# Two-layer attention with an adjacency matrix: folded query and key weights, and mixing feature-major for four row tiles at once

### Which function is being tuned?

```python
def layer(x, adj, wq, bq, wk, bk, wv, bv, scale):
    q = x @ wq.T + bq
    k = x @ wk.T + bk
    v = x @ wv.T + bv
    att = softmax(q @ k.T * scale, axis=-1)
    att = att + adj
    return relu(att @ v)

h = layer(x, adj, wq0, bq0, wk0, bk0, wv0, bv0, 1 / 16) + (x @ wres.T + bres)
h = layer(h, adj, wq1, bq1, wk1, bk1, wv1, bv1, 1 / 16) + h
out = layernorm(x + h)
```

### What was edited?

The query and key weights of a layer are folded on the chip into one matrix, so that scores are (x M + bias) times x, and x itself, split in two parts, stands in for the keys; what the biases add is a bias of the queries and one term for each row, which goes into the bias of the exponential. Queries and the residual are made for 512 rows at once. Mixing starts after the first four tiles of a layer: blocks of four row tiles are transposed side by side into one bank, and the values become the stationary operand, so the mixed result is feature-major (256 features by 512 rows). Layer 1 then needs no transposes of its input; the final result is transposed back before the normalization. The adjacency rows have eight buffers and are loaded four at a time. All loops are unrolled with constant waits. The core of the diff:

```diff
+            def turn_weights(layer):
+                pe.wait_ge(qk_loaded[layer], 2 * DMA)
+                for w in range(2):
+                    for cc in range(CC):
+                        for ic in range(CC):
+                            ins = nc.tensor.transpose(nat_ps(layer, w)[:, cc, ic * P:(ic + 1) * P],
+                                                      qk_raw[:, layer, w, ic, cc * P:(cc + 1) * P], ident[:])
+                    ins.then_inc(w_turned, 1)
+
+            def fold(layer):
+                ps = fold_ps(layer)
+                pe.wait_ge(nat_lo, 3 * layer + 3)
+                for ic in range(CC):
+                    for i, (a, b) in enumerate(PARTS):
+                        for cc in range(CC):
+                            ins = nc.tensor.matmul(ps[:, ic, 0:WIDE], q_nat[:, a, cc, ic * P:(ic + 1) * P],
+                                                   k_nat[:, b, cc, :], start=(i == 0 and cc == 0),
+                                                   stop=(i == 2 and cc == CC - 1))
+                    ins.then_inc(folded, 1)
...
-            def scores(layer, t, par, after_bank=None):
-                            ins = nc.tensor.matmul(scores_ps[:, j, :], q_hl[:, par, a, cc, :],
-                                                   k_hl[:, b, cc, j * BANK:(j + 1) * BANK],
-                                                   start=(i == 0 and cc == 0), stop=(i == 2 and cc == CC - 1))
+            def queries(gg, pair):
+                            ins = nc.tensor.matmul(pair[:, jc, :], m_hl[:, layer, a, ic, jc * P:(jc + 1) * P],
+                                                   x_hl[:, b, ic, at], start=(i == 0 and ic == 0),
+                                                   stop=(i == 2 and ic == CC - 1))
+            def score(n, c):
+                gg, par, t = n // GROUP, n // GROUP % 2, n % GROUP
+                if c == 0:
+                    pe.wait_ge(q_lo, 2 * gg + 2)
+                    if n:
+                        pe.wait_ge(exped, n)
...
+                        ins = nc.tensor.matmul(psum[:, c, :], q_hl[:, par, a, jc, t * P:(t + 1) * P],
+                                               x_hl[:, b, jc, c * BANK:(c + 1) * BANK],
+                                               start=(i == 0 and jc == 0), stop=(i == 2 and jc == CC - 1))
...
-            def mix_round(n, par, j):
-                        ins = nc.tensor.matmul(mixed_ps, mixT[:, par, a, bt, :],
-                                               v_hl[:, b, bt * D:(bt + 1) * D],
-                                               start=(bt == 0 and i == 0), stop=(bt == TILES - 1 and i == 2))
+            def turn(jj):
+                gg, j = jj // BLOCKS, jj % BLOCKS
+                pe.wait_ge(combined, (gg * GROUP + GROUP - 1) * CHUNKS + j // QUARTER + 1)
+                if jj >= 2:
+                    pe.wait_ge(mix_lo, jj - 1)
+                for k in range(GROUP):
+                    ins = nc.tensor.transpose(turned_ps(jj)[:, k * P:(k + 1) * P],
+                                              mix[:, (gg * GROUP + k) % SLOTS, j * P:(j + 1) * P], ident[:])
+                ins.then_inc(turned, 1)
+
+            def mix_block(jj):
...
+                for b in range(2):
+                    pe.wait_ge(mix_lo, jj + 1) if b else pe.wait_ge(mix_hi, jj + 1)
+                    for cc in range(CC):
+                        for a in range(2 - b):
+                            ins = nc.tensor.matmul(z_ps[:, cc, :], v_hl[:, a, j, cc * P:(cc + 1) * P],
+                                                   ring[:, jj % RING, b], start=(j == 0 and b == 0 and a == 0),
+                                                   stop=(j == BLOCKS - 1 and b == 1))
+                ins.then_inc(mixed, 1)
...
+            def tile(layer, t):
...
+                score(n, 3)
+                if t >= GROUP and late:
+                    turn(j0 + 1)
+                if t >= GROUP:
+                    turn(j0 + 2)
+                    mix_block(j0)
+                    turn(j0 + 3)
+                    mix_block(j0 + 1)
+                    mix_block(j0 + 2)
+                    mix_block(j0 + 3)
...
+            for batch in range(2, LAYERS * GROUPS):
+                sp.wait_ge(turned, BLOCKS * (batch - 1))
+                for k in range(GROUP):
+                    load_adj(batch * GROUP + k)
```

More of the change, by code:

```diff
@@ L41 @@
 Q_SCALE = D ** -0.5
[L43 to L48, removed]
+WIDE = D + 2
 PARTS = ((0, 0), (1, 0), (0, 1))
-WK, WQ, WV, WRES = range(4)
 def two_layer_attention(nc, x, xT, adj, weights, cols, rows, ident_in, out):
@@ L90, in two_layer_attention @@
+        var_eps = sb("var_eps", [P, GROUP])
+        inv_std = sb("inv_std", [P, GROUP])
         minus_half = sb("minus_half", [P, 1])
         eps = sb("eps", [P, 1])
[L95 to L99, removed]
-        psum = ctx.enter_context(nc.psum_tensor("psum", [P, 8, BANK], F32))
@@ L102, in two_layer_attention @@
[L102 to L119, removed]
@@ new lines, in nat_ps, with fold_ps @@
+        def nat_ps(layer, w):
+            bank = psum[:, w, :] if layer == 0 else second_pair[:, w, :]
+            return bank.rearrange("p (c n) -> p c n", c=CC)
+        def fold_ps(layer):
+            return psum[:, 2:4] if layer == 0 else first_pair
+        ident_loaded, cols_loaded, bv_loaded = sem("ident_loaded"), sem("cols_loaded"), sem("bv_loaded")
+        qk_loaded = [sem(f"qk_loaded{i}") for i in range(LAYERS)]
+        wv_loaded = [sem(f"wv_loaded{i}") for i in range(LAYERS)]
+        wres_loaded = sem("wres_loaded")
@@ L145, in two_layer_attention @@
-        consts_made = sem("consts_made")
-        normed = sem("normed")
-        stored = [sem(f"stored{i}") for i in range(2)]
+        eps_added, std_made, normed = sem("eps_added"), sem("std_made"), sem("normed")
         block = ctx.enter_context(nc.Block())
[L151 to L166, removed]
+        weight_view = "(c p) n -> p c n"
@@ L183, in _ @@
[L183 to L202, removed]
+            def load_qk(layer):
+                for w in range(2):
+                    sp.dma_start(qk_raw[:, layer, w], weights[layer][1 - w].rearrange(weight_view, p=P))\
+                        .then_inc(qk_loaded[layer], DMA)
@@ new lines, in _ @@
+            sp.dma_start(ident[:], ident_in).then_inc(ident_loaded, DMA)
+            load_qk(0)
+            load_x(0)
+            sp.dma_start(wres_raw, weights[0][3].rearrange(weight_view, p=P)).then_inc(wres_loaded, DMA)
+            load_x(1)
+            load_wv(0)
+            load_x(2)
+            load_x(3)
+            load_wv(1)
+            load_qk(1)
+            for n in range(4):
+                load_adj(n)
+            sp.wait_ge(wres_lo, 1)
+            sp.wait_ge(wv_lo, 2)
+            sp.wait_ge(row_const_made, 2)
@@ L205, in _ @@
+            for g in range(1, GROUPS):
+                for pair in range(2):
+                    store(g, pair)
+                if g + 1 < GROUPS:
+                    load_rows(g + 1)
+            for pair in range(2):
+                sp.wait_ge(stored[pair], DMA * GROUPS)
         @block.gpsimd
         def _(pool):
-            pool.dma_start(b_col[:], cols).then_inc(b_loaded, DMA)
-            for i, b in enumerate(rows):
-                pool.dma_start(b_row[:, i], b.partition_broadcast(P)).then_inc(b_loaded, DMA)
@@ L210, in _ @@
-            pool.dma_start(ident[:], ident_in).then_inc(b_loaded, DMA)
+            for i, b in enumerate((rows[0], rows[2])):
+                pool.dma_start(bv_row[:, i], b.partition_broadcast(P)).then_inc(bv_loaded, DMA)
             pool.memset(minus_half[:], -0.5).then_inc(consts_made, 1)
             pool.memset(eps[:], EPS).then_inc(consts_made, 1)
[L214 to L219, removed]
@@ L405, in _ @@
[L405 to L414 removed]
+                    act.wait_ge(q_made, 2 * gg + cc + 1)
@@ new lines, in tile @@
+            def tile(layer, t):
+                n = layer * TILES + t
+                j0 = layer * BLOCKS * GROUPS + (t - GROUP) * QUARTER
+                if t % GROUP == GROUP - 1 and t + 1 < TILES and not (layer and t == GROUP - 1):
+                    keep_q(n // GROUP + 1, second_pair if n == GROUP - 1 else first_pair)
+                if t >= GROUP:
+                    for k in range(3):
+                        keep_hi(j0 + k)
+                softmax(n)
+                if t >= GROUP:
+                    keep_hi(j0 + 3)
@@ new lines, in _ @@
+            act.dma_start(b_col[:], cols).then_inc(cols_loaded, DMA)
+            with nc.allow_non_contiguous_dma(reason="256 words of a bias, feature by partition"):
+                act.dma_start(bres_col[:], rows[1].rearrange("(c p) -> p c", p=P)).then_inc(cols_loaded, DMA)
+            turn_to_nat(0)
+            split_x(0)
+            act.wait_ge(wres_loaded, DMA)
+            nc.scalar.activation(wres_hl[:, 0], wres_raw, ACT.Copy).then_inc(wres_hi, 1)
+            keep_fold(0)
+            split_x(1)
@@ new lines, in _ @@
```

(284 more changed lines are left out.)

888 lines of the change are left out of this document (376 added, 512 removed).

### What did one profiled run look like?

The page is one execution under the profiler, slowest core; times in us unless marked ns, Lnnn a source line. Parts: engine busy times, 40 slices in busy tenths (PEclk is TensorE's granted clock), DMA queues, the critical chain, the costliest instruction groups (busy, mean ns, idle before and its releaser), DMA issues.

```text
span 521.9 us, 9440 instructions
## 1 busy us (share of the span) xinstructions
PE 504.7 (97%) x3520; PEld 469.4 (90%) x3520; DVE 360.7 (69%) x680; ACT 207.9 (40%) x360; POOL 57.7 (11%) x91
## 2 busy tenths in 40 slices
PE   4999989999999999999999997999999999999995
PEld 4999979999999999999999996999999999999995
DVE  3765786777666666667634779777777777777773
ACT  3872223334333333334446734333333333333340
POOL 2002220000000000000000134011111111111121
PEclk9999999999999999999999999999999999999999
DMA  6600005222222222222220000422222223222201
GB/s 196 242 1 2 0 3 201 100 82 82 82 80 80 80 80 80 80 80 82 82 82 1 1 1 10 172 102 102 102 102 100 100 100 100 100 100 102 102 21 41
DMA packets 13531, 42.53 MB, mean 81 GB/s; under 512 B 1360, under 2 KB 9296, under 8 KB 9408
## 3 DMA queue, kind: packets, MB, share of 16 engines
q1 hardware_dynamic: 7872, 36.70, 19.4%
q10 hardware_dynamic: 5424, 4.98, 3.1%
q0 software_dynamic: 208, 0.46, 0.4%
HBM read 40.05 MB, written 2.10 MB: 81 GB/s over the span
## 4 chain that ended last, share of the span: by engine, by line
PE 90%; DVE 6%; DMA 1%; issue 1%; ACT 1%; SPq 0%; POOL 0%; DVEq 0%; POOLq 0%
PE psum L706 34%; PE psum L677 30%; PE psum L693 10%; PE psum L622 9%; PE psum L633 6%; DVE mix L509 3%; DMA mix<-wq0T 1%; DVE chunk_max L493 1%; DVE mixT L514 1%; PE psum L717 1%; ACT probs L346 0%; DVE y L531 0%; DVE y_norm L455 0%; DVE y_norm L548 0%; ACT mixT L318 0%
## 5 line engine op out<-in xcount | busy, mean ns | idle before, releaser
L706 PE MATMUL psum<-v_hl,mixT 128*128 128x256 f32 x1536 | 213.1, 289 | 1.3 <-DVE y L531 1.3
L706 PEld LDWEIGHTS psum<-v_hl,mixT 128*128 128x128 f32 x1536 | 191.0, 190 | 1.9 <-issue 1.0
L677 PE MATMUL psum<-k_hl,q_hl 128*128 128x512 f32 x768 | 181.9, 391 | 0.0
L318 ACT ACTIVATE mixT<-psum 128x512 fp32r<-128x512 f32 x128 | 76.3, 598 | 240.1 <-PE psum L693 233.6
L677 PEld LDWEIGHTS psum<-k_hl,q_hl 128*128 128x128 f32 x768 | 141.7, 188 | 27.8
L514 DVE TENSOR_TENSOR mixT<-psum,mixT 128x512 fp32r<-128x512 f32 x128 | 87.8, 687 | 71.2 <-ACT mixT L318 71.2
L493 DVE TENSOR_REDUCE chunk_max<-psum 128x1 f32<-128x512 f32 x128 | 88.0, 690 | 37.1 <-PE psum L677 36.0
L509 DVE SCALAR_TENSOR_TENSOR mix<-probs,inv_sum,mix 128x512 f32<-128x512 f32 x128 | 101.1, 796 | 2.2 <-DMA mix<-adj 0.2
L693 PE MATMUL psum<-ident,mix 128*128 128x128 f32 x512 | 76.9, 273 | 3.4 <-DVE mixT L514 3.2
L346 ACT ACTIVATE probs<-psum,neg_max 128x2048 f32<-128x2048 f32 x32 | 63.0, 1968 | 21.8 <-DVE neg_max L566 21.8
L693 PEld LDWEIGHTS psum<-ident,mix 128*128 128x128 f32 x512 | 59.4, 140 | 7.6 <-issue 5.5
(11 more groups left out here) (45 smaller groups left out, 197.5 us busy)
## 6 DMA issues: line engine op xcount, KB each, us to landing
mix<-adj SPq DMA_DIRECT2D x32, 1024.0 KB, 5.0
x_t<-x_columns SPq DMA_DIRECT2D x8, 256.0 KB, 3.0
x_row<-x_rows ACTq DMA_DIRECT2D x16, 128.0 KB, 4.0
out<-y_norm ACTq DMA_DIRECT2D x16, 128.0 KB, 3.6
mix<-wk0T SPq DMA_DIRECT2D x1, 256.0 KB, 3.0
mix<-wq0T SPq DMA_DIRECT2D x1, 256.0 KB, 6.7
b_row<-bv POOLq DMA_DIRECT2D x2, 128.0 KB, 5.9
mix<-wv0T SPq DMA_DIRECT2D x1, 256.0 KB, 8.0
```

Source lines behind the costliest of these rows:

```text
L318: nc.scalar.activation(mixT[:, par, 0, BLOCKS * j:BLOCKS * (j + 1), :], turned_ps[:, j % 2, :].rearrange("p (k a) -> p k a", a=P), ACT.Cop ...
L677: ins = nc.tensor.matmul(scores_ps[:, j, :], q_hl[:, par, a, cc, :], k_hl[:, b, cc, j * BANK:(j + 1) * BANK], start=(i == 0 and cc == 0), ...
L706: ins = nc.tensor.matmul(mixed_ps, mixT[:, par, a, bt, :], v_hl[:, b, bt * D:(bt + 1) * D], start=(bt == 0 and i == 0), stop=(bt == TILES ...
```

### How long did it take before?

| | |
|---|---|
| time, median of 3 runs (lowest to highest) | 522.66 us (522.41 to 523.23) |
| profiled execution, span | 521.9 us |
| TensorE matmul busy | 504.7 us (97%) |
| VectorE busy | 360.7 us (69%) |
| ScalarE busy | 207.9 us (40%) |
| GpSimd busy | 57.7 us (11%) |
| chain that ended last, by engine | PE 90%, DVE 6%, DMA 1%, issue 1%, ACT 1% |
| mean granted TensorE clock | 0.999 |

### What did the forecast say?

The prediction took TensorE to bound the kernel: 522.7 us, less 15 for mixing and 24 for projections and folding, plus 13 of idle time, is 497; constant waits may save 2, giving 495 us, range 483 to 508.

### Faster or slower?

Change in run time: +2.5%.

The kernel became slower: 537.32 us (median; 533.52 to 538.09) against 522.94 us, a ratio of 1.0249 with a 95% interval of 1.0224 to 1.0274. The prediction was 495 us. The profiled execution has a span of 534.7 us; TensorE is busy 490.2 us of it, 14.5 us less than before, but idle for 44.5 us instead of 17.2.

The account below looks back on a forecast made before the run.

Parts of the forecast that it names:

- TensorE bounds the kernel in the steady state: Kernel before, 75 to 255 us: TensorE busy 179.43 of 180.00 us, so the sum is TensorE time plus idle at the seams.
- Mixing in 512 columns instead of 256 saves 15 us: Mixing matmuls of each row tile: 5.2 instead of 5.8 us, 0.4 to 0.6 a tile, about 15 us over 32 tiles.
- The projections and the folding save 24 us: Queries, residual, values and weight folding: 62 us (32, 24 and about 6) for 86.5 before, so 24 us less.
- TensorE's work falls by 39 us: Whole kernel: TensorE work saved, 15 us from mixing and 24 us from projections and folding.
- Idle time grows by 13 us: TensorE idle at the seams: about 4 us more at the start, 6 at layer starts, 3 at the end.
- The exposed softmax: First four tiles of each layer: no mixing covers the softmax, about 4 us a tile, part covered by values, some 6 us.
- The other side, adjacency rows landing together (543 us): Adjacency loads: four rows landing together cost 8 us for each of six groups, about 543 us; chance of slower 0.04.

### Why was the prediction wrong?

The prediction expected 28 us of gain: 39 us of work saved on TensorE and 2 us from constant waits, against 13 us more of idle time at the seams. Both the work and the idle time came out wrong. The step that made the kernel slower and not equal is the idle time: it held no term for the stores of finished rows and the loads of the next x rows, and these made the longest wait.

The main cause of the slower time is that one wait. The change puts the stores and the x rows on the same queue as the adjacency rows, behind a burst of four tiles (4 MB). One pair of stores took 13.3 us to land instead of 2.2, the x rows came after them, and VectorE waited 10.7 us in program order; TensorE stood still for 9.5 us and then worked for 5.3 us at the lower clock. With the stores and x rows issued ahead of the burst, and of a wait of the issuing engine just before it, the kernel took 525.1 us instead of 537.3: a ratio to the kernel before of 1.0009 (0.9987 to 1.0031). The Trainium skill, "DMA: Bandwidth & Descriptors", section "Queues, rings and completion order", says that each DMA engine consumes descriptors in ring order. This trace agrees: the last tile of the burst landed at 437.4 us and the first store behind it at 438.1, 13.3 us after its issue, against 2.2 us for the median store.

That leaves the 28 us that had been expected besides. Step by step:

- **TensorE bounds the kernel in the steady state: right.** After the change too, tiles there follow each other at the pace of TensorE's own chain, 12.75 us without query matmuls; before, it was 13.17 us in layer 0 and 12.95 in layer 1.
- **Mixing in 512 columns instead of 256 saves 15 us: mechanism right, term mis-sized.** The prediction took the score matmul's price as what is left of a tile of 88 matmuls, 12.81 us, after mixing and transposes. In layer 0 a tile also has two transposes of its result, 90 matmuls in 13.17 us, so the remainder was too small: 5.2 us for 24 score matmuls, where the chain shows 5.47. A block of mixing takes 1.38 us in the wide shape (six matmuls of 512 columns) and 1.44 in the narrow one (twelve of 256), 0.06 us over 128 blocks: 8 us. Putting the narrow shape back, with the stores already moved, cost 8.2 us (525.1 to 533.3).
- **The projections and the folding save 24 us: mis-sized.** By busy times of the groups they fell from 86.5 to about 75 us, 11 less. Queries and residual took 37.8 us instead of 32, folding with its transposes 13.0 instead of 6. The first twelve matmuls of the fold took 2.95 us and the first twelve of the residual 5.33 us, about twice their later pace. The prediction had no slow start; until 22.2 us TensorE went at half pace, in the kernel before until 15.2 us.
- **TensorE's work falls by 39 us: it fell by 14.5** (504.7 to 490.2 us busy). The two terms above make 19; the difference is, by an estimate, what the lower clock behind the two longest waits cost (2.7 and 1.5 us, half of the work done at that clock).
- **Idle time grows by 13 us: it grew by 27.3** (17.2 to 44.5 us). 9.5 are the wait for the x rows. The first tiles of layer 1 idle 8.6 us (280 to 320 us) and those of layer 0 3.7 (13 to 104 us), where the exposed softmax had been priced at some 6 for both layers. From 520 us to the end 9.4 us are idle: 10.5 us pass after the last mixing matmul, 4.6 in the kernel before, where 3 more were expected. The start idles 8.7 us in 13, against 7.0, where 4 more were expected; and 2.9 us are idle where the last group begins.
- **The exposed softmax: mechanism right, a term of it missed.** While GpSimd made the low part of the values, VectorE's combining took 4.84 us a tile; without that work, 2.74. The time from tile to tile fell only from 10.0 to 9.1 us, because the chain scores, maximum, exponential comes next, and the whole time only from 537.3 to 535.3 us. The Trainium skill, "SBUF — State Buffer", section "SBUF: two separate sides", says that VectorE and GpSimd share a port pair under an exclusive lock. The trace agrees: the median combine of 0.75 us becomes up to 2.95.
- **What idle time costs beside itself was left out.** After 3.4 us of waiting at the end of those tiles the granted clock was 0.50, and 18 score matmuls took 7.08 us. With the wait filled by repeated matmuls they took 4.38 us.
- **The other side, adjacency rows landing together (543 us): the time nearly right, but by luck.** No wait for an adjacency tile appears; they landed in order as expected. The burst hurt what was queued behind it, once, and not six times.

So the expected gain had not been there in full (14.5 of 39 us of work), the seams took it back, and the place of the stores made a kernel that was otherwise equal 2.5% slower. A kernel with the stores moved, most of the low part of layer 1's values left out on GpSimd and the wait ahead of mixing filled took 519.9 us (0.9932; 0.9909 to 0.9955); it leaves out a part of the computation, so it shows a price and is no replacement. It was not tried how far a shorter ending or a smaller group at each layer's start would go.

### What carries over to other kernels?

When a change moves transfers between queues, list for each queue what is issued in what order, and price each small transfer by the burst ahead of it; then ask which engine waits for it in program order. Take the price of an instruction from the chain of waits where it runs back to back, not from a remainder: here 0.06 us a block hung on it. A larger pipeline group does not only move work; it leaves its first members without cover and its last ones without company, and a long gap can be paid again in the clock.

### What did the runs show of the hardware?

- A matmul of 512 columns in these split float32 parts followed the last after 0.229 us (18 in 4.12), one of 256 after 0.119 us (12 in 1.43): doubling the width saves about 4%, not more.
- Half of a gap filled was not enough: TensorE waited 3.41 us ahead of layer 1's first mixing, and with repeated matmuls that left 1.97 us of it, the granted clock still fell (0.51 from 311 to 313 us); with 0.53 us left it stayed at 1.00. Where the last group begins, waits of 1.81 and 1.07 us within 5 us left it at 1.00 too (490 to 500 us of the kernel after).
- At the program's start matmuls of 512 columns followed each other after 0.43 us, later after 0.23. The clock column shows 1.00 there, but the trace holds no clock record of that time: its first one, at the full clock, begins at 22.2 us in the kernel after, at 23.3 with the stores moved and the GpSimd work cut, at 14.1 in the two kernels that also repeat value matmuls in the wait ahead of mixing, and at 15.2 in the kernel before, and the pace doubles at that moment in each. Where the record shows 0.50, behind the gap of 3.41 us, matmuls of this width also follow each other after 0.43 us. So the start reads as the lower level (1.2 GHz), and the 1.00 as a default.
- How long that start lasts differed from one profiled execution to another with identical code there: the first twelve residual matmuls took 5.33 us in one and 2.87 in another, and the first exponential began at 38.0 or 33.7 us. What decides it stays open.
